# Gathers in eight slots and scatters nine groups behind, in the edge stage of a graph layer

### Which function is being tuned?

```python
# x: (100000, 256) f32; src, dst: (25000,) i32, sorted by dst; w1, w2: (256, 256); b1, b2: (256,)
def mlp(h):
    return relu(h @ w1 + b1) @ w2 + b2
row, col = src, dst
msgs = mlp(x[col])
agg = segment_sum(msgs, row, num_segments=100000)
y = x + mlp(x + agg)
out = (y - mean(y)) / sqrt(var(y) + 1e-5)      # over each row
```

### What was edited?

Gathered messages get eight slots instead of four: the four new ones lie in part of `xtt`, the node stage's input buffer, which is free by then. Scatters run nine groups behind the gathers instead of seven. The loads of the first three edge groups (`sources`, `same`) stand among SyncE's last node stores, and every later one also waits until the gather of three groups before has landed; the slot of `xs` that an edge group uses follows on from the last node group's. For the last two node groups ScalarE scales all four row sets and GpSimd none.

```diff
--- before.py
+++ after.py
@@ -12,7 +12,6 @@
 
 J = 4
 ROWS = J * P
-AJ = 1
 
 
 def gnn_kernel(nc, x, xt, src, dst, w1, w2, b1, b2, out):
@@ -53,8 +52,8 @@
         sources = nc.dram_tensor("sources", (EG, P, J, D), F32, kind="Internal").ap()
         same_row = nc.dram_tensor("same_row", (EP,), F32, kind="Internal").ap()
 
-        NT, NX, NY, NV, NM, ND, NB = 6, 8, 4, 3, 4, 4, 3
-        BEHIND = 7
+        NT, NX, NY, NV, NM, ND, NB = 6, 8, 4, 3, 4, 8, 3
+        BEHIND = 9
 
         w1f, w2f = sb("w1f", [P, KD, D]), sb("w2f", [P, KD, D])
         w1h, w1l = sb("w1h", [P, KD, D], F32R), sb("w1l", [P, KD, D], F32R)
@@ -92,9 +91,15 @@
         xg = sb("xg", [P, NB, J, D])
 
 
-        md = sb("md", [P, ND, J, D])
+        md = sb("md", [P, 4, J, D])
         same = sb("same", [P, NM, ROWS])
         agg = xtt[:, 0:2]
+        more_md = xtt[:, 2:6].rearrange("p n k r -> p n (k r)").rearrange("p n (j d) -> p n j d", d=D)
+
+        def md_of(i):
+
+            n = i % ND
+            return (md, n) if n < 4 else (more_md, n - 4)
 
         xt_ps = ps("xt_ps", [P, KD, ROWS])
         hid_ps = ps("hid_ps", [P, KD, ROWS])
@@ -140,6 +145,14 @@
         msg_groups = messages.rearrange("(g p j) d -> g p j d", p=P, j=J)
         x_tail = x[(NG - 1) * ROWS:N, :].rearrange("(p j) d -> p j d", j=J)
         out_tail = out[(NG - 1) * ROWS:N, :].rearrange("(p j) d -> p j d", j=J)
+
+        def slot_of(i):
+
+            return (NG + i) % NX
+
+        def by_scalar(m):
+
+            return J if m >= NG - 2 else 1
 
         def uses(n, slot, slots):
 
@@ -173,15 +186,15 @@
 
             def load_edge(i):
                 if i == 0:
-                    for n in range(NB):
-                        sp.wait_ge(p_stored[n], 16 * uses(EG, n, NB))
                     sp.wait_ge(s_same_out, 16)
-                n = i % NX
+                if i >= 3:
+                    sp.wait_ge(e_md[(i - 3) % ND], 16 * J * ((i - 3) // ND + 1))
+                n = slot_of(i)
                 if i < NX:
-                    last = max(g for g in range(NG) if g % NX == n)
-                    sp.wait_ge(n_y, last + 1)
+                    sp.wait_ge(n_y, NG - NX + i + 1)
                 else:
                     sp.wait_ge(e_y, i - NX + 1)
+                sp.wait_ge(p_stored[i % NB], 16 * (i // NB + 1))
                 sp.dma_start(xs[:, n, :, :], sources[i]).then_inc(e_source[n], 16)
                 n = i % NM
                 if i >= NM:
@@ -204,7 +217,7 @@
                 if 0 <= m < NG:
                     n = m % NY
                     sp.wait_ge(n_norm_a, m + 1)
-                    sp.wait_ge(n_norm_p, m + 1)
+                    sp.wait_ge(n_norm_p, min(m + 1, NG - 2))
                     if m == NG - 1:
                         sp.dma_start(out_tail, ys[0:TAIL, n, :, :]).then_inc(n_stored[n], 16)
                     else:
@@ -214,7 +227,9 @@
                     n = i % NB
                     sp.wait_ge(p_x[n], 16 * J * (i // NB + 1))
                     sp.dma_start(sources[i], xg[:, n, :, :]).then_inc(p_stored[n], 16)
-            for i in range(EG):
+                if NG + 4 <= s < NG + 7:
+                    load_edge(s - NG - 4)
+            for i in range(3, EG):
                 load_edge(i)
 
         @block.gpsimd
@@ -250,9 +265,9 @@
                 if g < ET:
                     fetch_source(g)
                 m = g - 3
-                if m >= 0:
+                if 0 <= m < NG - 2:
                     pool.wait_ge(n_shift, m + 1)
-                    for j in range(AJ, J):
+                    for j in range(by_scalar(m), J):
                         last = pool.tensor_scalar(ys[:, m % NY, j, :], ys[:, m % NY, j, :], rstd[:, m % 3, j:j + 1],
                                                   shift[:, m % 3, j:j + 1], ALU.mult, ALU.add)
                     last.then_inc(n_norm_p, 1)
@@ -278,12 +293,15 @@
                             ys[:, n, j, :], None, bounds_check=N - 1, oob_is_err=False).then_inc(e_stored[n], 16)
                 if i < EG:
                     n = i % ND
+                    into, at = md_of(i)
                     if i >= ND:
                         pool.wait_ge(e_turned, i - ND + 1)
+                    elif i == 4:
+                        pool.wait_ge(n_low, NG)
                     for j in range(J):
                         t = i * J + j
                         pool.indirect_dma_start(
-                            md[:, n, j, :], None, messages,
+                            into[:, at, j, :], None, messages,
                             bass.IndirectOffsetOnAxis(ap=dst_idx[:, t:t + 1], axis=0)).then_inc(e_md[n], 16)
             for n in range(NY):
                 pool.wait_ge(e_stored[n], 16 * J * uses(EG, n, NY))
@@ -369,11 +387,11 @@
                     pe.wait_ge(e_md[t % ND], 16 * J * (t // ND + 1))
                     if t >= 1:
                         pe.wait_ge(e_scan, KD * t)
-                    transposes(xt_ps, md, t % ND).then_inc(e_turned, 1)
-                    pe.wait_ge(e_source[t % NX], 16 * (t // NX + 1))
+                    transposes(xt_ps, *md_of(t)).then_inc(e_turned, 1)
+                    pe.wait_ge(e_source[slot_of(t)], 16 * (t // NX + 1))
                     if t >= 1:
                         pe.wait_ge(e_low, t)
-                    transposes(hid2_ps, xs, t % NX).then_inc(e_turned_x, 1)
+                    transposes(hid2_ps, xs, slot_of(t)).then_inc(e_turned_x, 1)
                 m = i - 1
                 if m >= 0:
                     pe.wait_ge(e_hl, m + 1)
@@ -415,7 +433,7 @@
                 m = g - 3
                 if m >= 0:
                     act.wait_ge(n_shift, m + 1)
-                    for j in range(AJ):
+                    for j in range(by_scalar(m)):
                         last = nc.scalar.activation(ys[:, m % NY, j, :], ys[:, m % NY, j, :], ACT.Identity,
                                                     bias=shift[:, m % 3, j:j + 1], scale=rstd[:, m % 3, j:j + 1])
                     last.then_inc(n_norm_a, 1)
@@ -662,7 +680,7 @@
                         dve.wait_ge(n_stored[n], 16 * uses(NG, n, NY))
                     else:
                         dve.wait_ge(e_stored[n], 16 * J * (m // NY))
-                    dve.tensor_tensor(ys[:, n, :, :], out_ps[:], xs[:, m % NX, :, :], ALU.add).then_inc(e_y, 1)
+                    dve.tensor_tensor(ys[:, n, :, :], out_ps[:], xs[:, slot_of(m), :, :], ALU.add).then_inc(e_y, 1)
                 k = i + 1
                 if 0 <= k < EG:
                     dve.wait_ge(e_high, k + 1)
```

### Where does the old version spend its time?

One profiled execution on the slowest core, in us unless ns is written; L12 is line 12 of the kernel. 1 busy time (PEld: TensorE's weight loads), 2 busy tenths in 40 slices (PEclk: granted clock), 3 DMA queues, 4 the chain that ended last, 5 costly groups with the idle time before them and its releaser, 6 DMA issues.

```text
span 1835.8 us, 31720 instructions
## 1 busy us (share of the span) xinstructions
PE 1625.6 (89%) x10618; PEld 1467.3 (80%) x10618; DVE 1578.7 (86%) x3634; ACT 1251.8 (68%) x1815; POOL 1260.7 (69%) x1387
## 2 busy tenths in 40 slices
PE   0299999999999999999999999999498878787874
PEld 0199999999999999999999999999387767676764
DVE  8889888888888888888888888888498888888884
ACT  0088888888888888888888888887255554545453
POOL 0067777777777777777777777777647777777775
PEclk9999999999999999999999999999699999999997
DMA  3099999999999999999999999997745555555531
GB/s 154 0 329 386 385 386 386 384 389 384 388 385 385 386 388 384 388 385 386 385 387 386 388 385 386 389 384 295 255 146 178 171 178 173 177 170 178 172 115 68
DMA packets 169530, 551.81 MB, mean 301 GB/s; under 512 B 31002, under 2 KB 31338, under 8 KB 169368
## 3 DMA queue, kind: packets, MB, share of 16 engines
q1 hardware_dynamic: 134872, 475.46, 69.0%
q0 software_dynamic: 34496, 74.32, 12.2%
HBM read 295.93 MB, written 256.64 MB: 301 GB/s over the span
## 4 chain that ended last, share of the span: by engine, by line
PE 68%; POOL 13%; issue 9%; DVE 6%; ACT 2%; DMA 1%; POOLq 0%; DVEq 0%
PE out_ps L304 31%; PE hid_ps L295 31%; POOL out_dram L276 7%; POOL md L285 6%; PE out_ps L302 5%; DVE keys L474 2%; DMA md<-messages,dst_idx 1%; DVE turned L474 1%; PE xt_ps L311 1%; DVE xtt L685 1%; ACT ys L451 1%; DVE hid_ps L698 0%; DVE stats L615 0%; DVE hl L691 0%; ACT hh L446 0%
## 5 line engine op out<-in xcount | busy, mean ns | idle before, releaser
L256 POOL TENSOR_SCALAR ys<-ys,rstd,shift 128x256 f32<-128x256 f32 x588 | 495.5, 851 | 238.9 <-DVE shift L626 238.9
L304 PE MATMUL out_ps<-w2h,hl 128*128 128x256 f32 x1960 | 555.1, 283 | 0.0
L304 PE MATMUL out_ps<-w2l,hh 128*128 128x256 f32 x1960 | 553.0, 282 | 0.0
L304 PE MATMUL out_ps<-w2h,hh 128*128 128x256 f32 x1960 | 551.2, 281 | 0.0
L295 PE MATMUL hid_ps<-xth,w1h 128*128 128x512 f32 x980 | 388.8, 397 | 2.9 <-DVE hl L691 2.9
L295 PE MATMUL hid_ps<-xtl,w1h 128*128 128x512 f32 x980 | 389.8, 398 | 0.0
L295 PE MATMUL hid_ps<-xth,w1l 128*128 128x512 f32 x980 | 388.8, 397 | 0.0
L304 PEld LDWEIGHTS out_ps<-w2h,hh 128*128 128x128 f32 x1960 | 370.0, 189 | 6.0
L304 PEld LDWEIGHTS out_ps<-w2h,hl 128*128 128x128 f32 x1960 | 370.6, 189 | 0.0
L304 PEld LDWEIGHTS out_ps<-w2l,hh 128*128 128x128 f32 x1960 | 369.0, 188 | 0.0
L406 ACT ACTIVATE hid_ps<-hid_ps,b1c 128x512 f32<-128x512 f32 x392 | 259.3, 662 | 150.3 <-PE hid_ps L295 150.3
(11 more groups left out here) (90 smaller groups left out, 2251.5 us busy)
## 6 DMA issues: line engine op xcount, KB each, us to landing
xtt<-in_xt_dram SPq DMA_DIRECT2D x196, 512.0 KB, 8.7
messages<-ms SPq DMA_DIRECT2D x196, 512.0 KB, 6.7
xs<-in_x_dram SPq DMA_DIRECT2D x195, 512.0 KB, 6.0
out_dram<-ys SPq DMA_DIRECT2D x195, 512.0 KB, 7.3
sources<-xg SPq DMA_DIRECT2D x49, 512.0 KB, 7.9
xs<-sources SPq DMA_DIRECT2D x49, 512.0 KB, 3.7
same<-same_row SPq DMA_DIRECT2D x49, 256.0 KB, 3.5
xg<-in_x_dram,read_idx POOLq DMA_INDIRECT x196
```

Of the source, the lines that this page charges most:

```text
L256: last = pool.tensor_scalar(ys[:, m % NY, j, :], ys[:, m % NY, j, :], rstd[:, m % 3, j:j + 1], shift[:, m % 3, j:j + 1], ALU.mult, ALU.add)
L304: done = nc.tensor.matmul(out_ps[:, j, :], v[:, n, k, j * P:(j + 1) * P], w[:, k, :], start=False, stop=(at == len(parts) - 1))
```

### What were the times without the change?

| | before |
|---|---|
| median of 3 runs | 1838.35 us (1838.27 to 1838.91) |
| profiled execution, own time | 1837.94 us |
| its span | 1835.8 us |
| mean granted TensorE clock | 0.982 |
| PE / DVE / ACT / POOL busy | 1625.6 / 1578.7 / 1251.8 / 1260.7 us |
| first gather of messages begins | 1300.08 us |
| last scatter of results begins | 1828.68 us |

### What happened to the run time?

The edit saved 0.87% of the run time.

| | before | after |
|---|---|---|
| median | 1838.31 us (4 runs) | 1821.85 us (1821.73 to 1822.95, 4 runs) |
| ratio | 1 | 0.9913, 95% interval 0.9901 to 0.9925 |
| profiled execution: own time, span | 1837.94, 1835.8 us | 1822.95, 1821.2 us |

The change takes off 16.5 us.

What follows compares the result with a forecast made beforehand. GpSimd's stream of gathers and scatters was taken to bound the edge stage, with only its gaps to win: 1.9 + 10.0 + 4.0 + 6.0 = 21.9 us off, giving 1816.5 us, range 1811.5 to 1824.

Steps and rivals of the forecast that it cites:

- GpSimd's stream bounds the stage, and only its gaps can be won: Edge stage, last 535 us: GpSimd's 364 instructions follow every 1.30 us; their number stays, so only three gaps can shrink.
- Ten microseconds of gathers move into the first gap: GpSimd's 20.28 us idle after 28 gathers, before the first scaled result: two more groups in flight fill 10.0 us.
- 6 us of the tail's waits are covered: After the last gather GpSimd waits 5.08 us, then about 2 us more; nine groups of scatters left cover 6 us.
- The first result comes 4 us earlier: Start of the edge stage: first gathers land in 2.78 instead of 6.91 us with edge loads moved or paced; some 4 us.
- GpSimd starts 1.9 us earlier: First gather: freed of scaling the last node group, GpSimd waits only for the last message store; 1298.2 instead of 1300.08 us.
- All of the sum lies on the path that sets the end: Whole edge stage: all 21.9 us won in GpSimd's gaps were to shorten the kernel's time in full.
- The four result slots might set the pace: Edge stage: VectorE's additions wait for late scatters; a microsecond more a group over 40 groups gives 1857 us; slower overall: 0.03.

### Why was the prediction right, and where it missed?

The main cause of the measured 16.5 us is the greater distance between gathers and scatters. GpSimd's stream of 392 indirect transfers sets the pace of the edge stage, and its two long waits for a scaled result, 20.28 us ahead of the first scatter and 5.08 us after the last gather, shrank to 6.53 and 0.97 us. With the distance put back to seven groups, and all else of the change kept, they were 17.04 and 5.01 us and the kernel took 1835.71 us beside 1837.61 before: nearly the whole gain was gone. In that trace the last scatter still came 6.35 us earlier than before the change, but the closing DRAIN, 4.57 us longer with eight slots, took most of it back. Every point of the account:

- *GpSimd's stream bounds the stage, and only its gaps can be won.* Held. The steady part takes 10.29 us a group after the change as before, and all that was won up to the last scatter lies in a gap or in an earlier start.
- *Ten microseconds of gathers move into the first gap, and 6 us of the tail's waits are covered.* Held, the second a little too large. From the first scatter to the last it was 473.56 us and is 458.40, 15.2 less where 16.0 were forecast; with the eight slots and the distance alone it was 458.27. The waits over 0.30 us in the tail fell from 6.9 to 1.7 us (5.08 + 1.32 + 1.43 - 0.90, and 0.97 + 1.34 - 0.60), 5.2 instead of 6.0.
- *The first result comes 4 us earlier, since the gathers land without five edge loads beside them.* Held: from the first gather to the first scatter it was 55.04 us and is 51.26, 3.8 less, and the landing fell from 6.91 to 2.74 us. The Trainium skill, "DMA: Bandwidth & Descriptors", section "Anatomy of one DMA — SWDGE (gpsimd) path", gives a transfer from GpSimd a fixed cost of about 2.0 us, mostly the receipt of the write. By that page's figures one gather of 128 KB takes an estimated 2.3 us; the trace agrees roughly, with 2.74. The same landing took 2.71 to 2.78 us in all five kernels with the loads moved, and 6.59 to 6.91 in the three that issue them beside the gathers. With the loads alone changed the kernel took 1834.67 us beside 1838.34.
- *GpSimd starts 1.9 us earlier.* Missed on this trace: 0.26 us. The sum let the first gather start 4.0 us after the last message store's issue. With ScalarE's part alone it was 3.4 us (start 1297.66). But the change also puts three edge loads into the 20 us ahead of that store, and with them it was 5.4 us (1299.82). How large the miss is stays open between 0.1 and 1.6 us. Three more kernels had the full change's program up to there: with a pause in the tail the gathers began at 1299.74, with the distance put back at 1298.28, with the slots put back at 1298.80. And with the slots and the distance alone, where nothing ahead of the gathers differs from before, they began at 1300.96 instead of 1300.08.
- *All of the sum lies on the path that sets the end.* This step failed, and it is the larger miss: the sum had no term for what stands behind the last scatter. The last scatter came 19.2 us earlier, and 4.57 us were given back behind it, in GpSimd's closing DRAIN: 4.314 us before, 8.887 after. It was 8.887 us in all four kernels with eight slots, whatever the distance and whether or not a pause of 7.35 us stood in the tail; with four slots it was 4.314 us in the three kernels with seven groups behind, and 4.967 in the one with nine. So most of it goes with the slots, of which the kernel had no need: with four slots and nine groups behind, the wait ahead of the first scatter was 7.02 us and the time 1818.85 us beside 1837.61.
- *The four result slots might set the pace.* They did not. VectorE's additions wait 36.1 us in all for scatters to land, 2.9 us at the longest, but GpSimd's stream takes 10.29 us a group as before. In the tail three such waits remain, 2.5 us in all, and the chain that ended last passes through the landing of the scatter that one of them waits for (at 1766.53 us, 2.33 us long). Whether that is part of the 0.8 us missing in the tail is not shown.

In sum, on the two traces: 0.26 + 3.8 + 10.0 + 5.2 = 19.2 us up to the last scatter, less 4.6, is 14.6. The forecast's 21.9 us were 7.3 too many for the traces: 4.6 for the DRAIN, 1.6 for the start, 0.8 in the tail and 0.2 in the landing. Between the medians the forecast of 1816.5 us lay only 5.4 us under the 1821.85 measured, mainly because the traced execution after the change is 1.1 us above its median and the one before 0.4 under its own. That the time still fell inside the range was partly luck: its upper end, 7.5 us above the forecast, was not set for a term behind the last scatter.

What stays open is what the DRAIN does for so long, and which thing about the eight slots lengthens it: four more semaphores, or the second tensor that the gathers write to. The two were not parted. Nor was the greater distance run alone: the kernel with four slots and nine groups behind had the moved loads and ScalarE's scaling too.

### What carries over to other kernels?

Where one engine's stream of instructions sets the pace and still has gaps, count the gaps one by one: work that stands ready can be moved into them, and the distance between issue and use is the knob; try it with the buffers as they are before adding any, as here, beside the moved loads, it needed none. Look at what stands behind the last useful instruction too. The chain that ended last stopped at the last scatter, and 4.6 of 19.2 us were lost after it, in an instruction that only the listing of the closing line shows. And transfers that are moved ahead of a busy point go past some other transfer that something waits for; here it was the last message store.

### What did the runs show of the hardware?

GpSimd's closing DRAIN starts 2.6 us after the start of the last scatter, once the stream has waited for all scatters to land. It took 4314, 4967 or 8887 ns, the same to the nanosecond between different kernels: 4314 in three and 8887 in four. The differences from the shortest are 653 and 4573 ns, nearly as 1 to 7 (7 x 653 = 4571). A count of equal pieces of work would give that, but three lengths cannot show it, and what would be counted no run here tells.
